# A four-layer kernel with a mixture of experts: the first stacks' loads, the experts' normalise and the attention steps are moved or written out

### What is the reference?

```python
x = x + attention(layernorm(x), ctx, ctx)            # no weights, not causal
x = x + experts(layernorm(x))                        # router over 64 experts, 8 per token
x = x + causal_attention(layernorm(x), ctx; Wq, Wk, Wv, Wo)
x = x + block_ffn(layernorm(x))                      # 4 of 16 blocks of 64 per token

# experts:
scores = softmax(x @ gate_w.T); topk_w, topk_ids = top_k(scores, 8)
topk_w = topk_w / (topk_w.sum(axis=-1) + 1e-20)
h = silu(rows @ w_gate[e].T) * (rows @ w_up[e].T)    # rows sorted by expert
y = sum of the eight (h @ w_down[e].T) * topk_w
```

### Which lines change?

Three things are changed. (1) SyncE issues the twelve loads of the first two steps' stacks inside prepare, after the third batch's write and after a wait for the first batch's; `qst0`, `split_parts` and the semaphores of both are owned outside, so that they live through both stages. SyncE does not wait for the last writes any more: the attention waits on the writes (`stacks_written`) before each pair of later loads. (2) In Route, DVE makes a small `offset` = -mean * rstd instead of the normalise, and ScalarE normalises as `rows = x * rstd + offset` in slot 4; the copy of the logits also goes to ScalarE (slot 7), and DVE's max moves to slot 8. (3) `emit` writes out every step of both attentions, on all engines.

```diff
@@ prepare, SyncE
-                for b in range(BATCH - 2):
+                for b in range(BATCH):
                     write(b, b % 2)
-                for u in range(2):
-                    write(BATCH - 2 + u, u)
-                for u in range(2):
-                    sp.wait_ge(written[u], 16 * KINDS * (BATCH // 2))
+                    if b == 2:
+                        sp.wait_ge(written[0], 16 * KINDS)
+                        for part in range(2):
+                            load_stacks(sp, k.q0_stack, k.k0_stack, k.qst0, k.kst, k.stack0_in, 0, part)
@@ new, the loop that load(st) had
+def load_stacks(sp, q_stack, k_stack, qst, kst, stack_in, b, u):
+    half = HSTEP * SEQ
+    part = u % 2
+    for stack, tile in ((q_stack, qst), (k_stack, kst)):
+        rows = stack[bass.ds(b, 1)].rearrange("b t (d h) n -> d (b t) (h n)", d=DH)[:, :, part * half:(part + 1) * half]
+        at = 0
+        for run, n in enumerate(RUNS):
+            src = rows[:, run:run + 1].to_broadcast([DH, n, half]) if tile is qst else rows[:, 0:n]
+            sp.dma_start(tile[at:at + n * DH, u].rearrange("p s n -> p (s n)"), src).then_inc(stack_in[u], 16)
+            at += n * DH
@@ attention
-        def emit(eng, step, last=LOOPED):
-            for i in range(1 + side.lag):
-                for u in range(4):
-                    step((i, u))
-            with eng.Fori(1 + side.lag, last) as i:
-                for u in range(4):
-                    step((i, u))
-            for i in range(last, STEPS // 4 + 1):
+        def emit(step):
+            for i in range(STEPS // 4 + 1):
                 for u in range(4):
                     step((i, u))
@@ attention, SyncE, load(st)
+                    if causal or not (isinstance(i, int) and i == 0 and u < 2):
+                        if not causal and part == 0:
+                            sp.wait_ge(k.stacks_written[u // 2], 16 * KINDS * (i + 1))
+                        load_stacks(sp, q_stack, k_stack, qst, kst, stack_in, b, u)
@@ Route.vector
-            for j in range(2):
-                nc.vector.tensor_scalar(self.rows[:, u, j, 0:D], self.tile(i, u, j), self.moments[:, j, 0:1],
-                                        self.rstd[:, j:j + 1].bitcast(F32), ALU.subtract, ALU.mult).then_inc(self.xn_ready, 1)
-        elif slot == 7:
-            dve.wait_ge(self.logits_ready, m + 1)
-            nc.vector.tensor_copy(self.logits[:], self.logits_ps()).then_inc(own, 1)
-            dve.wait_ge(own, 18)
+            nc.vector.scalar_tensor_tensor(self.offset[:], self.moments[:, :, 0], -1.0, self.rstd[:].bitcast(F32),
+                                           ALU.mult, ALU.mult).then_inc(self.offset_ready, 1)
+        elif slot == 8:
+            dve.wait_ge(self.logits_copied, m + 1)
             for j in range(2):
                 nc.vector.max(self.best[:, j, :], self.logits[:, j, :]).then_inc(own, 1)
-        elif slot == 8:
@@ Route.scalar
-        if slot == 6:
+        if slot == 4:
+            act.wait_ge(self.offset_ready, 2 * i + u + 1)
+            if not isinstance(i, int) or i > 0:
+                act.wait_ge(self.rows_out[u], 16 * i)
+            for j in range(2):
+                self.nc.scalar.activation(self.rows[:, u, j, 0:D], self.tile(i, u, j), ACT.Identity, bias=self.offset[:, j:j + 1],
+                                          scale=self.rstd[:, j:j + 1].bitcast(F32)).then_inc(self.xn_ready, 1)
+        elif slot == 7:
+            act.wait_ge(self.logits_ready, 2 * i + u + 1)
+            self.nc.scalar.copy(self.logits[:], self.logits_ps()).then_inc(self.logits_copied, 1)
+        elif slot == 6:
```

More of the change, by code:

```diff
@@ L131, in _ @@
             sp.wait_ge(loaded, 16 * len(pairs))
+KINDS = 2
 def prepare(nc, k):
@@ L148, in prepare @@
         rest = sb("split_rest", [P, 2, 2, DC * SEQ], F32)
-        parts = sb("split_parts", [P, 2, 2, 3, DC * SEQ], BF16)
+        parts, written = k.split_parts, k.stacks_written
         ps = ctx.enter_context(nc.psum_tensor("ps_prep", [P, 8, 512], F32))
@@ L163, in prepare @@
         split = sem("split")
-        written = [sem("written0"), sem("written1")]
-        KINDS = 2
         K0, Q0 = 0, 1
@@ L337, in attention @@
         kst = k.kst
-        qst = sb("qst", [ROWS + MROWS, 4, HSTEP, SEQ], BF16)
+        qst = sb("qst", [ROWS + MROWS, 4, HSTEP, SEQ], BF16) if causal else k.qst0
         v_raw = sb("v_raw", [P, 2, 2, D], F32)
@@ L355, in attention @@
         outs_qd = ps[:, 7, :].rearrange("p (j n) -> p j n", j=2)
-        stack_in = [sem(f"stack_in{j}") for j in range(4)]
+        stack_in = [sem(f"stack_in{j}") for j in range(4)] if causal else k.stack0_in
+        used.extend([] if causal else k.stack0_in + k.stacks_written)
         v_in = [sem("v_in0"), sem("v_in1")]
@@ L410, in _ @@
             def _(sp):
-                half = HSTEP * SEQ
                 def load(st):
@@ L417, in load @@
                         side.before_load(sp, i, u // 2)
-                    for stack, tile in ((q_stack, qst), (k_stack, kst)):
-                        rows = stack[bass.ds(b, 1)].rearrange("b t (d h) n -> d (b t) (h n)", d=DH)[:, :, part * half:(part + 1) * half]
-                        at = 0
-                        for run, n in enumerate(RUNS):
-                            src = rows[:, run:run + 1].to_broadcast([DH, n, half]) if tile is qst else rows[:, 0:n]
-                            sp.dma_start(tile[at:at + n * DH, u].rearrange("p s n -> p (s n)"), src).then_inc(stack_in[u], 16)
-                            at += n * DH
+                    if causal or not (isinstance(i, int) and i == 0 and u < 2):
+                        if not causal and part == 0:
+                            sp.wait_ge(k.stacks_written[u // 2], 16 * KINDS * (i + 1))
+                        load_stacks(sp, q_stack, k_stack, qst, kst, stack_in, b, u)
                     if part == 0:
@@ L444, in _ @@
                 side.sync_first(sp, lambda: load((0, 0)))
-                emit(sp, step, last=STEPS // 4 - 1 - side.lead)
+                emit(step)
                 side.sync_last(sp)
@@ L546, in step @@
                         side.tensor(pe, st, s)
-                emit(pe, step)
+                emit(step)
                 side.tensor_last(pe)
@@ L605, in step @@
                         cut(st)
-                emit(dve, step)
+                emit(step)
                 side.vector_last(dve, divided)
@@ L663, in step @@
                         side.scalar(act, st, s)
-                emit(act, step)
+                emit(step)
                 side.scalar_last(act)
@@ L698, in open @@
         self.newton = sb("newton", [P, 2], F32)
+        self.offset = sb("offset", [P, 2], F32)
         self.rows = sb("rows", [P, 2, 2, D + E], F32)
@@ L974, in vector @@
         elif slot == 13:
-            dve.wait_ge(own, 26)
+            dve.wait_ge(own, 25)
             nc.vector.tensor_reduce(self.total[:, 1, :], self.chosen[:], AX.X, ALU.add).then_inc(own, 1)
@@ L979, in vector @@
         elif slot == 14:
-            dve.wait_ge(own, 28)
+            dve.wait_ge(own, 27)
             nc.vector.scalar_tensor_tensor(self.total[:, 2, :], self.total[:, 0, :], 1e-20, self.total[:, 1, :], ALU.mult, ALU.add).then_inc(own, 1)
@@ L983, in vector @@
                 nc.vector.max(self.top[:, j, :], self.now[:, j, :]).then_inc(own, 1)
-            dve.wait_ge(own, 31)
+            dve.wait_ge(own, 30)
             rank, low, high = (self.slot[:, n] for n in range(3))
@@ L1984, in build @@
         constants(nc, k, ctx)
-        prepare(nc, k)
-        attention(nc, k, "a0", k.q0_stack, k.k0_stack, dram["ctx"], 1.0 / float(np.sqrt(np.float32(D))), False, k.ao, Route())
+        with ExitStack() as first:
+            k.qst0 = first.enter_context(nc.sbuf_tensor("a0_qst", [ROWS + MROWS, 4, HSTEP, SEQ], BF16))
+            k.split_parts = first.enter_context(nc.sbuf_tensor("split_parts", [P, 2, 2, 3, DC * SEQ], BF16))
+            k.stack0_in = [first.enter_context(nc.semaphore(f"a0_stack_in{j}")) for j in range(4)]
+            k.stacks_written = [first.enter_context(nc.semaphore(f"stacks_written{u}")) for u in range(2)]
+            prepare(nc, k)
+            attention(nc, k, "a0", k.q0_stack, k.k0_stack, dram["ctx"], 1.0 / float(np.sqrt(np.float32(D))), False, k.ao, Route())
         with ExitStack() as late:
```

14 lines of the change are left out of this document (6 added, 8 removed).

### What did one profiled run look like?

How to read it: one execution, slowest core, us unless ns; L and a number is a source line. 1 busy time by engine, 2 the same in 40 slices (tenths; PEclk the granted TensorE clock), 3 DMA queues, 4 the chain that set the end, 5 groups by cost and what they waited for, 6 DMA issues and landing times. The chain is left out here.

```text
span 1115.3 us, 21575 instructions
## 1 busy us (share of the span) xinstructions
PE 929.7 (83%) x5686; PEld 629.2 (56%) x5686; DVE 600.6 (54%) x1805; ACT 365.2 (33%) x893; POOL 526.1 (47%) x511
## 2 busy tenths in 40 slices
PE   1178787768099999999999999917888996799998
PEld 1135444447067777777777777614666764465665
DVE  6568989977044444444444444445887751233220
ACT  3426545533022222222222222211555662212211
POOL 5400667776567777777777777504425000111010
PEclk9999989999599999999999999966999997699999
DMA  6565454204366566666666766366776422000000
GB/s 217 176 161 146 86 115 91 41 26 149 113 197 219 179 212 196 210 195 203 197 216 204 216 220 222 104 252 207 227 218 183 130 63 92 0 15 10 15 19 19
DMA packets 78863, 160.69 MB, mean 144 GB/s; under 512 B 18448, under 2 KB 44048, under 8 KB 76480
## 3 DMA queue, kind: packets, MB, share of 16 engines
q1 hardware_dynamic: 59264, 112.23, 34.3%
q0 software_dynamic: 19520, 47.41, 13.7%
HBM read 118.09 MB, written 41.22 MB: 143 GB/s over the span
## 5 line engine op out<-in xcount | busy, mean ns | idle before, releaser
L1306 PE MATMUL ex_ps<-ex_w_gu,ex_rows_t 128*128 x640 | 261.2, 490 | 0.5 <-ACT ex_rows_t L1373 0.5
L1273 POOL DMA_INDIRECT expert_outs<-ex_result,slot_places x160 | 157.4, 984 | 69.2 <-DVE ex_result L1419 57.3
L1268 POOL DMA_INDIRECT ex_rows<-moe_rows,slot_tokens x160 | 153.9, 962 | 54.2 <-issue 48.8
L886 POOL DMA_INDIRECT expert_lists<-rt_number,rt_idx x128 | 124.5, 973 | 104.6 <-DVE rt_idx L993 61.8
L1325 PE MATMUL ex_ps<-ex_w_down,ex_hidden_t 96*128 x640 | 166.6, 382 | 1.0 <-DVE ex_hidden_t L1411 1.0
L621 ACT ACTIVATE a_probs<-a_ps 128x512 f32<-128x512 f32 (+1 forms) x256 | 133.4, 541 | 88.5 <-PE a_ps L483 47.3
L1379 ACT ACTIVATE ex_act_g<-ex_ps 128x192 f32<-128x192 f32 x160 | 53.0, 331 | 320.7 <-PE ex_ps L1306 320.7
L466 PE MATMUL a_ps<-stacked_keys,a_qst 96*128 96x256 bf16 (+1 forms) x512 | 108.5, 284 | 46.7 <-DMA stacked_keys<-k_stack 21.6
L1419 DVE TENSOR_SCALAR ex_result<-ex_ps,ex_rows 128x256 f32<-128x256 f32 x160 | 77.4, 484 | 93.5 <-PE ex_ps L1325 93.5
L1306 PEld LDWEIGHTS ex_ps<-ex_w_gu,ex_rows_t 128*128 128x128 f32 x640 | 109.9, 192 | 10.1 <-issue 1.9
L1325 PEld LDWEIGHTS ex_ps<-ex_w_down,ex_hidden_t 96*128 96x128 f32 x640 | 108.3, 189 | 12.1 <-issue 2.3
(11 more groups left out here) (223 smaller groups left out, 1398.4 us busy)
## 6 DMA issues: line engine op xcount, KB each, us to landing
ex_w_gu<-in_w_gu_dram SPq DMA_DIRECT2D x64, 384.0 KB, 3.4
gathered<-expert_outs SPq DMA_DIRECT2D x16, 1024.0 KB, 5.7
ex_w_down<-in_w_down_dram SPq DMA_DIRECT2D x64, 192.0 KB, 4.0
a_qst<-q_stack SPq DMA_DIRECT2D x32, 192.0 KB, 3.9
stacked_keys<-k_stack SPq DMA_DIRECT2D x32, 192.0 KB, 4.0
a_qst<-q_stack SPq DMA_DIRECT2D x32, 128.0 KB, 3.8
stacked_keys<-k_stack SPq DMA_DIRECT2D x32, 128.0 KB, 3.8
k_stack<-split_parts SPq DMA_DIRECT2D x8, 384.0 KB, 2.6
```

The source lines that it names most:

```text
L886: nc.gpsimd.indirect_dma_start(k.lists, bass.IndirectOffsetOnAxis(ap=self.idx[:, t, s:s + 1], axis=0), self.number[:, t, s:s + 1], None).t ...
L1268: nc.gpsimd.indirect_dma_start(rows[:, t % R, :], None, k.xn.rearrange("t p d -> (t p) d"), bass.IndirectOffsetOnAxis(ap=k.ids[:, begin + ...
L1273: nc.gpsimd.indirect_dma_start(k.outs, bass.IndirectOffsetOnAxis(ap=k.places[:, begin + t:begin + t + 1], axis=0), result[:, t % R], None) ...
L1306: last = pe.matmul(ps[:, 2 + j % 2, 0:2 * FF], rows_t[:, j % 2, c * P:(c + 1) * P], w_gu[:, bass.ds(ring, 1), c, :].rearrange("p a n -> p ...
```

### What were the times without the change?

| | |
|---|---|
| three timed runs | 1116.52, 1119.69, 1126.0 us; median 1119.69 |
| the profiled run | 1117.19 us, span 1115.3 us, mean granted clock 0.94 |
| prepare | 0 to 53.15 us |
| a0 and its tables | 53.15 to 299.99 us |
| experts | 299.99 to 735 us |
| a1 | 735 to 932 us |
| finish | 932 to 1115 us |
| busy share of the span | PE 83%, DVE 54%, POOL 47%, ACT 33% |

### What did the forecast say?

Neither PE nor POOL is full, so a chain binds: POOL's scatters wait for DVE's slot indices, and the experts follow the last scatter. −9.7 − 0.8 − 1.5 = −12.0 from 1118.44 gives 1106.4 us, range 1100 to 1114.

### What happened to the run time?

Run time went down by 0.95%.

The changed kernel takes 1108.8 us (median of 11 runs), the kernel before 1119.69 (11 runs): ratio 0.9905, 95% interval 0.9878 to 0.9933, so 7.5 to 13.7 us less, 10.6 in the middle. A second comparison of the same two kernels gave 0.9883 (0.9847 to 0.9920). The forecast was 1106.4 with 1100 to 1114.

What follows compares the result with a forecast made beforehand.

Steps and rivals of the forecast that it cites:

- A: Preparation's end and start of attention a0: early loads bring step 0's exponential scores 9.7 us earlier (8.1 to 11.1).
- the growth of the preparation: In the preparation, the fourth pair of writes goes out and lands later behind twelve loads: 1.4 us, range 0.8 to 3.0.
- The cover of 0.6 for step 2's stacks: Start of a0: step 2's stacks land near 62.9, before PE wants them at 63.5, 0.6 us to spare.
- B: Steps of a0 up to index 4: written-out steps −2.0, moved normalise +1.2, so 0.8 us gained.
- C: Experts' start: follows POOL's last scatter as before, 10.5 us earlier; POOL's 5.33 issue gap stays.
- D: Causal attention a1: removing the loop's turns saves 1.5 us (0 to 3).
- third rival: Written-out code must be fetched: four stops on DVE, PE or ScalarE, +9.3 us in sum, 1127.7; chance 0.04.
- the giving back: Preparation grows by 4 and ScalarE holds exponentials 0.7 in each of five units: −6.6, 1111.8; chance 0.20.

Runs made afterwards that it cites:

- threaded kernel with VectorE's rows: Kernel before with early loads issued three at a time between the writes, steps written out, normalise and logits' copy on VectorE: 1105.04 us, ratio 0.9827.
- threaded kernel with ScalarE's: Changed kernel with its early loads issued three at a time between the writes; against the kernel before: 1107.78 us, ratio 0.9852.

### Why was the prediction right, and which of its steps were not?

**A held nearly, just under its slow bound.** Forecast 9.7, bounds 8.1 to 11.1, at step 0's exponential scores; measured 7.7 there, 8.2 at step 1's first reduction (68.06 to 59.83), and 7.8 at step 4 on the mean of two traces. The term that was mis-sized is the growth of the preparation, 1.4, "nearer the low end, because only two of the four groups of loads are still in flight by then": it was 3.07, since the write's signal came 4.4 after its issue, with the DMA engines full. With 3.0 the forecast's chain gives 54.7 for the first reduction; measured is 54.62. Threading the loads brings the preparation back to 49.98, which shows the block of loads as the cause. The rest up to 7.7 is the way of step 0's maxima by DMA: from step 1's first reduction to the exponential scores 5.95 passed (59.83 to 65.78), where the forecast took 5.43. The cover of 0.6 for step 2's stacks was not there either: PE waited 0.80 and 1.44 for them.

**The missing wait at the end** was worth 2.0 in the trace with that edit alone. The forecast's own terms say the same if its growth is left out: the next block's first DMA at 49.70 + 0.36 + 0.85 = 50.9 instead of 53.15, and measured is 51.07. In the sum the forecast's 1.4 of growth left 0.85 of it; the 3.07 that came ate it all.

**B failed, by its sign.** The forecast had −2.0 for the written-out steps and +1.2 for the moved normalise. At an equal clock the written-out steps gain 2.3 to 2.9, a little more than forecast. The term that failed is the moved normalise: it costs 2.6 to 3.3, more than twice what was put. Together the two make the stretch 0.3 to 0.8 longer at an equal clock (115.00 against 114.66 and 114.73; 0.8 by the line), not 0.8 shorter. The rest of the 3.5 that the traces of the two kernels differ by is the clock, some 2.8 by the line.

Three things in the step were wrong. The pair of Identities takes 1.09, not 0.69. The loss is not in three units of five: at the full clock step 5 (unit 0) takes 11.17 and 11.18 instead of 10.45 to 10.78, as forecast or a little more, but step 7 (unit 1, where the forecast had none) also takes 11.22 and 11.23 in three traces with a clock of 0.85 to 0.90, instead of 10.86 to 11.01 in three written-out ones with VectorE's rows at 0.85 to 0.89. And the forecast took the clock as given. Whether ScalarE's rows lower it is not shown: the stretch had a mean of 0.89 over the five traces with ScalarE's rows and 0.90 over the nine others.

The second edit therefore did what it says and still did not pay. The window of the stretch in the threaded kernel with VectorE's rows:

```profile
80.18:191.93 111.75, 91.67 (x822) 54.22 (x819) 102.18 (x358) 64.17 (x139) 62.08 (x64) 0.92 0.47 109
```

and in the threaded kernel with ScalarE's:

```profile
80.01:195.01 115.00, 92.76 (x822) 55.66 (x819) 98.31 (x349) 70.18 (x154) 62.20 (x64) 0.91 0.46 105
```

DVE, 102.18 us of 111.75, is the busiest engine; 3.87 less of it (and 6.01 more on ScalarE) comes with a stretch that is 3.25 longer. In unit 0 the rows show why: the work that left is on the chain of offset, rows, turn, logits, and the engine that took it does it later and slower (1.09 instead of 0.73). For the other units this is argued from unit 0.

**C** said that the experts would follow the last scatter by the same distance. They follow 2.2 later in the first pair of traces (297.81 − 282.37 against 303.17 − 289.94) and 0.2 later in the second, so C held there. The last scatter's own move contains the issue gap's 2.3 in the first pair and none of it in the second (4.87 against 4.84). The forecast had taken that gap as fixed. With POOL's code unchanged it was 3.01 to 3.03 in four of the five traces with ScalarE's rows, and 4.60 to 5.79 in the nine others; why was not tried. Experts' start: −4.0 on the mean instead of −10.5.

**D** gave nothing: from a1's first reduction to finish's first PE work 167.90 and 167.65 before, 167.34 and 168.22 changed. Its parts show what the sum hides. The eight steps that were a loop took 78.50 and 77.77 before, 77.03 and 77.30 changed, 0.97 less on the mean, where 1.5 was forecast; four even ones of them take 9.05 to 9.07 instead of 9.35 to 9.50. The four steps ahead of them, written out in both kernels, took 37.97 and 38.71 before, 38.80 and 39.98 changed, 1.05 more, with PE waiting 2.6 for stacks instead of 1.8 and 1.9; why was not tried.

**The sum.** The traces show 6.5, of which 1.9 is finish; the timed runs show 10.6, 7.5 at the least. Both traced executions of before were faster than their kernel's median (1117.19 and 1114.13 against 1119.69), those of the changed kernel lay nearer theirs (1108.52 against 1108.8, 1109.50 against 1111.08), so part of the difference is the choice of executions. The clock goes with it: both traces of before had 0.940 over the whole span, while its timed executions had means of 0.932 to 0.937 on three chips. In 31 of them on one chip the time fell by some 5.7 us for each 0.01 of clock (a straight line), which makes the choice worth 2 to 5 us, an estimate. In which stage the typical run of before loses the rest is not shown. That the total came out within 2.4 of the forecast is partly luck: A was 2 short, B had the wrong sign, D added nothing, and the timed gain is larger than the traced one for a reason that the forecast does not have. Its third rival, the fetching of code, did not come, and its second, the giving back (−6.6), is what the traces look like.

On fetching, the longest gap marked issue on PE, DVE or ScalarE between step 4 and the experts is 0.97 us, in the looped and in the written-out traces alike. The Trainium skill, "Runtime: NRT & Kernel Launch", section "Instruction fetch mechanics", had said that fetching straight code is mostly hidden, and for these engines the traces agree. The stall that the page names is for a branch whose target lies outside the fetched window; no run here shows whether a turn of this loop is one. The turn seen on DVE cost 0.41, which so does not contradict the page, as the prediction has it.

**A better kernel.** Loads threaded, rows on VectorE, logits' copy on ScalarE, steps written out: 1102.3 us against before's 1120.44 on the same chip, ratio 0.9817 (0.9777 to 0.9857); its interval lies under that of the changed kernel's first comparison and just overlaps the second's. It is the lowest of the ratios in the table and was timed in one comparison only. Against the same kernel with the logits on VectorE (0.9827) nothing can be told apart.

### What carries over to other kernels?

Transfers that are moved ahead take their place in the issuing queue from what was there: put them into its gaps a few at a time and look at who waits for the landing of what stands behind them. Moving work off the busiest engine did not pay here, since that work is itself a link of the chain: time the operation on its new engine, and see what that engine, in order, stands for before it. Compare stretches at an equal granted clock before a difference is put down to the code. Where an unedited stage moves by 4 us between traces, as finish does here, a difference of that size in one trace is no verdict: take a second trace of both kernels.

### What did the runs show of the hardware?

- On ScalarE, two Identities of 128x256 with scale and bias took 1.09 us together; one plain copy of 128x256 took 0.37, and a pair of copies 0.69.
- A write of 384 KB was signalled 4.4 us after its issue behind twelve loads, with a DMA share of 1.06; the median is 2.6.
- PE's granted clock went to 0.50, 1.2 GHz, for stretches of several microseconds within a0 and back, at other places in each trace; the stretch compared above had a mean of 0.83 to 0.94, and 0.01 of it went with some 0.7 us of 112 to 120 (an estimate from fourteen traces).
- A gap of 3.01 to 5.79 us marked issue stands once in POOL's row of scatters in every trace, always before the 114th of 128, in straight code that no kernel changed.
